# A mixture-of-experts block loop: expert weights as the stationary operand for gate and value

### Which function is being tuned?

```python
x = x + tanh(g_xattn[0]) * attention(layernorm(x), ctx)      # 8 heads of 32, causal
xt = layernorm(x).reshape(-1, 256)                           # 2048 tokens
topv, topi = top_k(xt @ Wg.T, 2)
w = softmax(topv)
g = einsum('th,efh->etf', xt, W1) + b1[:, None, :]           # 8 experts, f = 512
v = einsum('th,efh->etf', xt, W2) + b2[:, None, :]
h = silu(g) * v
eo = einsum('etf,ehf->eth', h, W3) + b3[:, None, :]
x = x + tanh(g_ffn[0]) * combine(w, topi, eo)
```

### What does the change do?

The two operands of the gate and value products change places. 128 columns of the weights are now loaded as the stationary operand and the 128 transposed token columns move, so a block has 48 matmuls of 128 columns where it had 12 of 512 columns. The result has features on partitions, so `h` needs no transpose. Bias becomes a value per partition: ScalarE adds it inside silu and VectorE adds it inside the multiplication, each in four pieces of 128 columns; VectorE copies a block's bias columns to a fixed place first. `h` is split from its fp32 form in SBUF. The third product runs one block behind instead of two. The transposes of rows get two PSUM banks. GpSimd's loop is unrolled, and its indirect DMAs take their row numbers straight from the tables without a copy to a fixed column. The broadcast load of biases shrinks from 5,120 KB to the third bias alone.

```diff
# ScalarE
-                act.activation(gv[:, 0:F], gv[:, 0:F], ACT.Silu).then_inc(silu_done, 1)
+                act.wait_ge(g_mm, i + 1)
+                for m in range(FT):
+                    last = act.activation(act_g[q][:, m * P:(m + 1) * P], gvp[q][:, 0, m * P:(m + 1) * P], ACT.Silu,
+                                          bias=bslot[q][:, m:m + 1], scale=1.0 / WS)
+                last.then_inc(silu_done, 1)
...
-                act.activation(hT[q][HI], hTp, ACT.Copy).then_inc(hT_hi, 1)
+                act.activation(hT[q][HI], hh, ACT.Copy, scale=1.0 / WS).then_inc(hT_hi, 1)
...
# ScalarE, one block
+            def blk(i, q4):
+                silu(i, q4 % 2)
+                if not isinstance(i, int) or i + 1 < BLOCKS:
                     turn_out(i + 1, 1 - q4 % 2)
+                h_high(i, q4 % 2)
+                gate(i - 1, 1 - q4 % 2, (q4 + 3) % 4)
...
# GpSimd
-                pool.tensor_copy(row_in[q][:, :], idx_g[:, bass.ds(i, 1)]).then_inc(row_in_done, 1)
-                pool.wait_ge(row_in_done, i + 1)
-                pool.sem_inc(stood_alone, 1)
                 pool.indirect_dma_start(xg[q], None, rows,
-                                        bass.IndirectOffsetOnAxis(ap=row_in[q][:, :], axis=0),
+                                        bass.IndirectOffsetOnAxis(ap=idx_g[:, i:i + 1], axis=0),
...
-                pool.tensor_copy(row_out[q][:, :], idx_s[:, bass.ds(i, 1)]).then_inc(row_out_done, 1)
-                pool.wait_ge(row_out_done, i + 1)
...
# TensorE
-                for m in range(2):
-                    mm = split_mm(gvp[q][:, m, :], lambda a, k: xgT[q][:, (a * KT + k) * P:(a * KT + k + 1) * P],
-                                  lambda c, k: w_hl[c][:, bass.ds(at + (m * WE + k * F), F)])
-                mm.then_inc(gv_mm, 1)
-
-            def turn_h(i):
...
+                for which, done in enumerate((g_mm, val_mm)):
+                    for m in range(FT):
+                        mm = split_mm(gvp[q][:, which, m * P:(m + 1) * P],
+                                      lambda a, k: w_hl[a][:, bass.ds(at + (which * WE + k * F + m * P), P)],
+                                      lambda c, k: xgT[q][:, (c * KT + k) * P:(c * KT + k + 1) * P])
+                    mm.then_inc(done, 1)
...
+            def blk(i, q, u4, n4, here, before):
                 gv_mul(i, q, here)
-                turn_h(i - 1)
-                if not last:
+                if n4 is not None:
                     turn_in(i + 1, u4, n4)
-                y_mul(i - 2, q, before)
-
+                y_mul(i - 1, 1 - q, before)
...
# VectorE
-                dve.tensor_tensor(hh, gv[:, 0:F], gv[:, F:2 * F], ALU.mult).then_inc(h_done, 1)
+                for m in range(FT):
+                    last = dve.scalar_tensor_tensor(out=hh[:, m * P:(m + 1) * P], in0=gvp[q][:, 1, m * P:(m + 1) * P],
+                                                    scalar=bslot[q][:, FT + m:FT + m + 1],
+                                                    in1=act_g[q][:, m * P:(m + 1) * P], op0=ALU.add, op1=ALU.mult)
+                last.then_inc(h_done, 1)
...
+            def blk(i, q4, before, here, after):
+                gate_for(i, q4, here)
+                if after is not None:
+                    bias_for(i + 1, 1 - q4 % 2, after)
+                h_out(i, q4 % 2)
+                y_out(i - 1, 1 - q4 % 2, before)
+                h_low(i, q4 % 2)
```

More of the change, by code:

```diff
@@ L48 @@
 EW = WC * WE
-EB = 2 * F + D
+FC = 2 * FT
 ROW = D + E
+RA = 10240
 HI, LO = 0, 1
@@ L73, in constants, with flamingo_kernel @@
     return c
-def flamingo_kernel(nc, x, y, g, wattn, bcol, brow, wgate, wffn, bffn, consts, out):
+def flamingo_kernel(nc, x, y, g, wattn, bcol, brow, wgate, wffn, fcol, frow, consts, out):
     ctx = ExitStack()
@@ L93, in flamingo_kernel @@
         w_hl = [sb("ffn_w_hi", [P, E * EW], F16), sb("ffn_w_lo", [P, E * EW], F16)]
-        region_a = sb("region_a", [P, E * EB], F32)
+        region_a = sb("region_a", [P, RA], F32)
         region_x = sb("region_x", [P, NT * D], F32)
@@ L165, in flamingo_kernel @@
         at[0] = 0
-        gv = carve(region_w, 2 * F)
+        act_g = [carve(region_w, F) for _ in range(2)]
         hh = carve(region_w, F)
@@ L170, in flamingo_kernel @@
         yo = [sb(f"y_out_{i}", [P, D], F32) for i in range(2)]
+        fc = sb("ffn_bias_cols", [P, E * FC], F32)
+        bslot = [sb(f"slot_bias_{i}", [P, FC], F32) for i in range(2)]
+        b3r = region_a[:, 0:E * D]
         def rt(name, n=NT * E, dt=F32):
@@ L192, in flamingo_kernel @@
         idx_g = sb("gather_rows", [P, BLOCKS], I32)
-        row_in = [sb(f"row_in_{i}", [P, 1], I32) for i in range(4)]
-        row_out = [sb(f"row_out_{i}", [P, 1], I32) for i in range(2)]
         idx_f = rt("idx_f", BLOCKS)
@@ L208, in flamingo_kernel @@
         gvp = [ps[:, 0:2, :], ps[:, 2:4, :]]
-        hTp = ps[:, 4, :]
-        xTp = ps[:, 5, :].bitcast(F16)
+        xTp = [ps[:, 4 + i, :].bitcast(F16) for i in range(2)]
         yp = [ps[:, 6, :], ps[:, 7, :]]
@@ L218, in flamingo_kernel @@
          o_mm, lt_mm, mt_mm, rt_mm, r_mm, pv_mm, q_hi, q_st, k_hi, k_st, v_done, max_done, mneg_done,
-         mrow_done, exp_done, rden_done, umul_done, ctxhi_done, ctx_done, x1_done, logit_done, row_in_done,
-         row_out_done, route_v, route_a, route_mm, table_mm, idx_done, comb_done, hot_done, xgT_mm, xgT_done, gv_mm, g_done,
-         v_half, silu_done, h_done, hT_mm, hT_hi, hT_done, y_mm, y_done, yo_done, added) = (
+         mrow_done, exp_done, rden_done, umul_done, ctxhi_done, ctx_done, x1_done, logit_done, route_v, route_a, route_mm, table_mm, idx_done, comb_done, hot_done, xgT_mm, xgT_done, g_mm, val_mm,
+         bias_slot, gate_slot, silu_done, h_done, hT_hi, hT_done, y_mm, y_done, yo_done, added) = (
             sem(name) for name in (
@@ L227, in flamingo_kernel @@
                 "o_mm lt_mm mt_mm rt_mm r_mm pv_mm q_hi q_st k_hi k_st v_done max_done mneg_done "
-                "mrow_done exp_done rden_done umul_done ctxhi_done ctx_done x1_done logit_done row_in_done "
-                "row_out_done route_v route_a route_mm table_mm idx_done comb_done hot_done xgT_mm xgT_done gv_mm g_done "
-                "v_half silu_done h_done hT_mm hT_hi hT_done y_mm y_done yo_done added "
+                "mrow_done exp_done rden_done umul_done ctxhi_done ctx_done x1_done logit_done "
+                "route_v route_a route_mm table_mm idx_done comb_done hot_done xgT_mm xgT_done g_mm val_mm "
+                "bias_slot gate_slot silu_done h_done hT_hi hT_done y_mm y_done yo_done added "
             ).split())
@@ L297, in _ @@
                              (bo[:, :], brow.rearrange("a d -> (a d)").partition_broadcast(P)),
-                             (g_raw[:, :], g.partition_broadcast(P))):
+                             (g_raw[:, :], g.partition_broadcast(P)),
+                             (fc[:, :], fcol)):
                 sp.dma_start(dst, src).then_inc(small_in, 16)
@@ L373, in _ @@
             sp.wait_ge(exp_done, B * HG)
-            sp.dma_start(region_a[:, :], bffn.rearrange("a d -> (a d)").partition_broadcast(P),
+            sp.dma_start(b3r, frow.rearrange("a d -> (a d)").partition_broadcast(P),
                          ).then_inc(bias_in, 16)
@@ L471, in _ @@
             attn_w_high(3)
-            act.wait_ge(small_in, 64)
+            act.wait_ge(small_in, 80)
             act.activation(gw[HI][:, :, :].rearrange("p k e -> p (k e)"), gw_raw[:, :], ACT.Copy,
@@ L524, in _, with silu @@
                 act.activation(ex[:, tiles], diff[:, tiles], ACT.Exp).then_inc(route_a, 1)
-            def silu(i):
-                act.wait_ge(g_done, i + 1)
-                act.activation(gv[:, 0:F], gv[:, 0:F], ACT.Silu).then_inc(silu_done, 1)
+            def silu(i, q):
+                act.wait_ge(bias_slot, i + 1)
+                if begun(i - 1):
+                    act.wait_ge(h_done, i - 1)
+                    act.sem_inc(stood_alone, 1)
+                act.wait_ge(g_mm, i + 1)
[3 more added lines that the diff above has]
+                last.then_inc(silu_done, 1)
             def h_high(i, q):
-                act.wait_ge(hT_mm, i + 1)
+                act.wait_ge(h_done, i + 1)
                 if begun(i - 1):
                     act.wait_ge(y_mm, i - 1)
-                act.activation(hT[q][HI], hTp, ACT.Copy).then_inc(hT_hi, 1)
+                act.activation(hT[q][HI], hh, ACT.Copy, scale=1.0 / WS).then_inc(hT_hi, 1)
             def turn_out(i, q):
@@ L539, in turn_out @@
                 if begun(i - 1):
-                    act.wait_ge(gv_mm, i - 1)
-                act.activation(xgT[q], xTp[:, 0:4 * P], ACT.Copy).then_inc(xgT_done, 1)
+                    act.wait_ge(val_mm, i - 1)
+                act.activation(xgT[q], xTp[q][:, 0:4 * P], ACT.Copy).then_inc(xgT_done, 1)
             def gate(i, q, q4):
@@ L549, in _ @@
             turn_out(0, 0)
+            silu(0, 0)
             turn_out(1, 1)
-            silu(0)
```

(122 more changed lines are left out.)

### Where does the old version spend its time?

The page is one execution under the profiler, slowest core; times in us unless marked ns, Lnnn a source line. Parts: engine busy times, 40 slices in busy tenths (PEclk is TensorE's granted clock), DMA queues, the critical chain, the costliest instruction groups (busy, mean ns, idle before and its releaser), DMA issues.

```text
span 441.7 us, 9252 instructions
## 1 busy us (share of the span) xinstructions
PE 314.4 (71%) x2844; PEld 216.0 (49%) x2867; DVE 284.0 (64%) x573; ACT 205.5 (47%) x334; POOL 235.3 (53%) x241
## 2 busy tenths in 40 slices
PE   0676777867777865310489888888989897979840
PEld 0464556655665643210255555555655564656530
DVE  3554989989897887589066555656565655555540
ACT  4266776876767657110234343434443434343320
POOL 6054665748566553326415655656565656555441
PEclk9869999999998999655599999999999999999995
DMA  7847365563554550185102323223332323232210
GB/s 250 239 146 167 121 174 165 189 192 119 166 162 146 136 180 25 47 321 184 44 19 37 57 37 55 41 48 46 48 48 37 60 42 48 44 60 37 41 14 0
DMA packets 28933, 44.10 MB, mean 100 GB/s; under 512 B 6544, under 2 KB 23056, under 8 KB 28784
## 3 DMA queue, kind: packets, MB, share of 16 engines
q1 hardware_dynamic: 21424, 34.36, 25.0%
q0 software_dynamic: 7488, 9.48, 13.2%
HBM read 29.04 MB, written 9.37 MB: 87 GB/s over the span
## 4 chain that ended last, share of the span: by engine, by line
DVE 23%; PE 19%; issue 18%; DMA 18%; POOL 11%; SPq 4%; ACT 3%; POOLq 1%; DVEq 1%; ACTq 0%
PE ps L720 14%; DMA region_x<-token_rows,row_in 7%; DMA region_a<-k_lo 7%; POOL out L685 6%; DVE rden L1028 6%; DVE row_max L1018 4%; SPq L314 3%; DVE row_max L1017 2%; DVE ctx_lo L1039 2%; DMA out<-y_out,row_out 2%; PE ps L770 2%; POOL region_x L673 2%; DVE region_w L1296 2%; POOL region_x L663 2%; DMA constants<-in_consts 1%
## 5 line engine op out<-in xcount | busy, mean ns | idle before, releaser
L720 PE MATMUL ps<-ffn_w_hi,region_x 128*128 x312 | 100.2, 383 | 11.1 <-issue 10.0
L685 POOL DMA_INDIRECT out<-y_out,row_out x39 | 62.5, 1603 | 62.3 <-ACT y_out L547 34.2
L1292 DVE COPY slot_gate<-region_x 128x1 f32 x39 | 6.0, 154 | 85.4 <-PE ps L720 85.4
L673 POOL DMA_INDIRECT region_x<-token_rows,row_in x39 | 41.9, 1075 | 33.3 <-POOL row_in L670 31.1
L720 PE MATMUL ps<-ffn_w_lo,region_x 128*128 x156 | 59.6, 382 | 0.0
L595 POOL TENSOR_TENSOR ffn_w_lo<-region_w,ffn_w_hi 128x1024 f16<-128x1024 f32 (+1 forms) x24 | 51.3, 2140 | 13.7 <-ACT region_w L398 13.6
L720 PE MATMUL ps<-ffn_w_hi,region_w 128*128 x312 | 57.5, 273 | 0.2 <-DVE region_w L1309 0.2
L535 ACT ACTIVATE region_w<-ps 128x512 f16<-128x512 f32 x39 | 23.3, 597 | 66.4 <-PE ps L933 66.4
L720 PEld LDWEIGHTS ps<-ffn_w_hi,region_x 128*128 128x128 f16 x312 | 30.7, 99 | 46.8 <-issue 15.2
L1296 DVE SCALAR_TENSOR_TENSOR region_w<-ps,region_a 128x512 f32<-128x512 f32 x78 | 50.2, 686 | 0.5
L720 PE MATMUL ps<-ffn_w_lo,region_w 128*128 x156 | 42.5, 273 | 0.0
(11 more groups left out here) (157 smaller groups left out, 728.9 us busy)
## 6 DMA issues: line engine op xcount, KB each, us to landing
region_w<-in_wffn SPq DMA_DIRECT2D x24, 512.0 KB, 4.2
region_a<-in_bffn SPq DMA_DIRECT2D x1, 5120.0 KB, 14.6
region_a<-in_y SPq DMA_DIRECT2D x8, 256.0 KB, 3.6
region_a<-q_hi SPq DMA_DIRECT2D x16, 128.0 KB, 3.0
region_a<-k_hi SPq DMA_DIRECT2D x16, 128.0 KB, 3.4
out<-region_x SPq DMA_DIRECT2D x8, 256.0 KB, 4.8
token_rows<-x2h SPq DMA_DIRECT2D x8, 256.0 KB, 2.3
region_x<-in_x SPq DMA_DIRECT2D x1, 1792.0 KB, 12.2
```

The source lines that it names most:

```text
L673: pool.indirect_dma_start(xg[q], None, rows, bass.IndirectOffsetOnAxis(ap=row_in[q][:, :], axis=0),).then_inc(xg_in[q], 16)
L685: pool.indirect_dma_start(out_flat, bass.IndirectOffsetOnAxis(ap=row_out[q][:, :], axis=0), yo[q][:, :], None, bounds_check=N - 1, oob_is_ ...
L720: mm = pe.matmul(dst, left(a, k), right(c, k), start=(n == 0), stop=(n == 3 * kts - 1))
```

### How fast was the old version?

| | |
|---|---|
| time, median of 3 | 444.05 us |
| span of the profiled execution | 441.7 us |
| TensorE matmuls busy | 314.4 us (71%) |
| TensorE weight loads busy | 216.0 us (49%) |
| VectorE busy | 284.0 us (64%) |
| ScalarE busy | 205.5 us (47%) |
| GpSimd busy | 235.3 us (53%) |
| granted TensorE clock, 205 to 420 us | 0.96 of full |

### What was predicted before the run?

GpSimd and TensorE shared the block loop's limit; with the copies gone TensorE would bound it at 2.7 + 0.2 + 1.3 + 0.3 = 4.5 us, taken as 4.65. Saving 39 times 0.62, 24 us, gives 420 us, range 408 to 447.

### Faster or slower?

Change in run time: +4.4%.

The changed kernel takes 463.18 us (median of 4 runs, 462.86 to 465.61) against 443.6 us of the kernel before (median of 4, 442.73 to 444.58): a ratio of 1.044, 95% interval 1.040 to 1.048. It is about 20 us slower, where 420 us had been predicted.

What follows compares the result with a forecast made beforehand.

Steps and rivals of the forecast that it cites:

- 48 matmuls of 128 columns at 0.056 us each: Gate and value on TensorE: 48 short matmuls, each with its own weight load, make 2.7 us a block.
- the other way out: Gate and value: loads at register offsets can't issue every 0.056 us; 449 us at 0.075, about 514 at 0.109; slower 0.17.
- The fp32 transposes of h: TensorE in the block loop: the four transposes go, removing 0.44 us a block.
- Both copies and their waits: GpSimd in the block loop: removing them saves some 1.8 us a block, so GpSimd falls behind TensorE as a limit.
- The spacing: Chain of indirect adds, each waiting for the last to land: about 4 us at the trace's end, should stay just below.
- A block was to take 4.5 us on TensorE: Block loop: gate and value 2.7, row transposes 0.2, third product 1.3 and loop turn 0.3 make 4.5 us.
- TensorE's other terms: Block loop besides gate and value: row transposes 0.2, third product 1.3, loop turn 0.3 us a block.
- the 0.15 us allowed for bad overlap: Block loop: 4.65 us a block taken instead of TensorE's 4.5, for what overlaps badly.
- The turn of the loop: TensorE stands still 1.22 us at each turn of its four-block loop, counted as 0.3 us a block.
- The third product one block earlier: End of the kernel: shortens the tail by 1 or 2 us, left as reserve for a slower start.

Runs made afterwards that it cites:

- the run with half of them: Changed kernel with the value weights alone loaded from a fixed place, leaving 16 of 32 register computations a block: 419.78 us, ratio 0.945 to the kernel before.

### Why was the prediction wrong?

The main cause of the slowdown is that TensorE's instruction stream can't feed 128-column matmuls at the rate of the array when each weight tile needs a computed address. Gate and value take 3.8 us a block instead of 2.6 us before. With all loads and matmuls kept and the address computations taken out, all of them by loading always from expert 0 or 30 of 32 a block by one address for all loads, the changed kernel took 416.7 and 416.5 us instead of 463.2. So at least 46 us, more than twice the loss, hang on those instructions.

- The forecast priced 48 matmuls of 128 columns at 0.056 us each, 2.7 us a block. This is the step that failed, a term of the sum that was mis-sized. The price came from eight attention matmuls with fixed addresses in one short burst, which showed the array's rate and not the rate at which instructions with computed addresses arrive. Measured: 0.17 us for the first two groups of three after the third product, then 0.23 to 0.27 us, 3.8 us for 48. The difference, 1.1 us a block over 39 blocks, is 43 us, the distance from the forecast 420 us to the measured 463; the smaller misses below nearly cancel.
- The forecast named the other way out: if loads at register offsets can't be issued that fast, the kernel takes 449 us at 0.075 us a matmul and 514 us at 0.109. That was the right mechanism, and the measured rate, 3.8 / 48 = 0.079 us, lies near the lower of the two; by the same sum it gives some 457 us. It had a chance of 0.17. The only row with such offsets at a short length, the third product at 0.109 us, could not size it: the twelve 256-column matmuls with fixed addresses at 110.62 us of the same trace also come 0.109 us apart, so that row showed the width of the matmuls. What would have sized it are the register instructions in the trace of the kernel before, a pair for three matmuls every 0.237 us in its third product (287.19 to 287.67 us), 0.079 us a matmul.
- The fp32 transposes of h were to go, 0.44 us a block. They went, and nothing that took their place in ScalarE and VectorE held up TensorE (it waited 1.5 and 1.3 us for them in all). The swap paid 0.44 us and cost 1.2.
- Both copies and their waits were to go from GpSimd, so that it falls behind TensorE as a limit, with indirect adds about 4 us apart or just below. With that part alone the kernel before fell from 445.0 to 436.5 us. In the changed kernel GpSimd is no limit (37 of its 39 adds waited for ScalarE's rows), but only because TensorE had become slow. The spacing was a second miss: the 4 us came from the end of the old trace, where no gather lies between two adds (4.08 and 3.67 us). With the address computations taken out by loading always from expert 0, the adds came 4.64 us apart on average and set the pace. In the kernel before they did not come every 5.01 us either, but 4.85 to 6.25 us apart, 5.28 on average.
- A block was to take 4.5 us on TensorE, 4.65 with what overlaps badly. Loading always from expert 0, a turn of TensorE's loop that nothing held up took 4.44 us a block (281.88 to 299.63 us: 2.68 for gate and value, 0.22 for the transposes of rows, 1.31 for the third product and 0.23 for the turn). So TensorE's other terms hold when the instruction stream keeps up. That this run's 416.7 us lie so near 420 is in part luck: the 0.15 us allowed for bad overlap happened to cover the indirect adds, which had been sized 0.6 us too low.
- The turn of the loop was put at 1.22 us. It grew to 1.47 to 1.51 us, 0.09 us a block. With the value weights alone at a fixed place it was 0.7 to 1.1 us, so the growth goes with the computations; how isn't shown.
- The third product one block earlier was to shorten the tail by 1 or 2 us, as a reserve for a slower start. The tail got 4.0 us shorter and the start 3.1 us slower.

The balance of a block against the kernel before, in us, from starts on TensorE: gate and value +1.20 (3.79 for 2.59), transposes of h -0.44, transposes of rows +0.12, the turn +0.09, and waits, most of them for gathered rows, -0.43 (before, a mean block of 5.28 less 0.29 for the turn and 4.56 for a block without a wait). Together +0.54, which is 5.82 - 5.28 as measured up to 370 us; the three stretches at the lower clock make it 0.57 over the whole loop.

### What carries over to other kernels?

Count the instructions that TensorE's sequencer, which issues its instructions one after another, must pass for each matmul, the ones that profiles don't list as busy included, before cutting long matmuls into short ones: the streamed columns may stay equal while each tile of a run-time-chosen weight brings a register computation of its own. Take the price of a matmul from a row with the same addressing and a run as long as the one planned; the first matmuls after a slower product run from a lead and show a rate that doesn't last. Mixing short matmuls with computed addresses among long ones, or among ones with fixed addresses, may hide part of the computations, as the run with half of them showed. And when a run removes one limit, look what sets its pace before reading its time as the price of what was removed.

### What did the runs show of the hardware?

- The limit is a rate of the instruction stream and not a delay of each matmul. Three weight loads, three matmuls and two register instructions pass every 0.237 us, with 256-column matmuls (0.33 us of array time, where the stream gains) as with 128-column ones (0.167 us, where it loses). In gate and value of the changed kernel the lead lasts for two groups of three matmuls, and after a turn of the loop there is none.
- 16 address computations a block instead of none made gate and value 0.3 us longer, 32 made them 1.1 us longer. In the kernel's time that is 3 and 46 us (419.8 and 463.2 against 416.7), because with none the indirect adds, 4.64 us apart, set the pace.
- One register instruction stands before two matmuls and one before the third. The trace records 32 and 46 ns for them, 78 ns together, and the group takes 0.237 us with both and 0.167 us, the array's time, without: at least 0.07 us for the two. Whether all of it is their own time or in part a load waiting for the register's new value wasn't tried.
- A weight load whose address is in a register is as fast as one with a fixed address (0.167 us a group of three in both), as long as the register isn't computed anew. The run with the address in a register was made once (416.5 us).
